# One core, attention layer with feed-forward: x1 kept whole, up projection by row halves, inverse sums spread by TensorE, another order in the feed-forward stage

### What does this kernel compute?

```python
qkv = x @ w_qkv.T + b_qkv            # x [2, 2048, 1024], 32 heads of 32, 8 kv heads
q, k = apply_rope(q), apply_rope(k)
out = softmax(causal(q @ k.T / sqrt(32))) @ v
x = layernorm(x + out @ w_o.T + b_o)
t = x[:, perm].reshape(tokens, 16, 64)          # heads of the feed-forward part
t = einsum('bhd,hdm->bhm', t, up)               # up [16, 64, 256]
t = gelu(t)
t = einsum('bhm,hmd->bhd', t, down)             # down [16, 256, 64]
x = layernorm(x + t.reshape(tokens, 1024)[:, unperm])
```

### What was edited?

- `attend` inverts batch 0's sums later and stores each inverse as three F32R parts that add up to it; `mix` does batch 1's.
- `mix` loads 96 x 512 values of these parts for a chunk and spreads them over the partitions by one matmul for each tile with a 0/1 matrix (`spread`); VectorE multiplies from PSUM. x1 is stored once, as it is.
- The norm centres straight from PSUM and keeps its reciprocal in PSUM; there is no `norm_mean`.
- VectorE cuts the next chunk's a_lo before it adds the last tile of this one. This is the order of before, written at the other side of the loop's edge.
- `feed` loads x1 with two heads on the 128 partitions, ScalarE and VectorE make t_hi and t_lo, and each head's matmuls read 64 rows: three products, high by high, high by low, low by high. The residual is added by VectorE. The norm of chunk c-1 is centred and squared during chunk c, and its root, reciprocal, scaling and scatter follow during chunk c+1. Up to four chunks of x1 are held.

```diff
+def invert(dve, sums, parts, done):
+    dve.reciprocal(sums, sums).then_inc(done, 1)
+    for i in range(3):
+        dve.wait_ge(done, 2 * i + 1)
+        dve.tensor_copy(parts[:, i, :], sums).then_inc(done, 1)
+        if i < 2:
+            dve.wait_ge(done, 2 * i + 2)
+            dve.tensor_tensor(sums, sums, parts[:, i, :].bitcast(F32), ALU.subtract).then_inc(done, 1)
...
     def dve_centre(self, dve, n, z, pieces=range(NPIECE)):
         dve.wait_ge(self.summed, n * 2 + 3)
-        dve.tensor_scalar(self.mean[:, :], self.psum[:, 0, :], 1.0 / D, None, ALU.mult).then_inc(self.centred, 1)
...
+        for i in pieces:
+            dve.scalar_tensor_tensor(out=self.piece(z, i), in0=self.psum[:, 0, :].unsqueeze(1).to_broadcast([P, PIECE, CH]),
+                                     scalar=-1.0 / D, in1=self.piece(z, i), op0=ALU.mult, op1=ALU.add).then_inc(self.centred, 1)
...
-        dve.reciprocal(self.root[:, :], self.root[:, :]).then_inc(self.scaled, 1)
+        dve.reciprocal(self.psum[:, 1, :], self.root[:, :]).then_inc(self.scaled, 1)
...
@@ mix
             def load_inv(c):
-                for k in range(KT):
-                    sp.wait_ge(divided, (c - 1) * KT + k + 1)
-                    sp.dma_start(inv[:, k % IR, :], inv_source(c, k)).then_inc(inv_loaded[k % IR], DMA)
+                if c >= 2:
+                    sp.wait_ge(inv_spread, (c - 1) * KT)
+                sp.dma_start(inv[:, c % 2, :].bitcast(F32),
+                             inv_parts[c // CPB, :, :, (c % CPB) * CH:(c % CPB + 1) * CH].rearrange("a h t -> (a h) t")).then_inc(inv_loaded[c % 2], DMA)
...
+                for i in range(NPIECE):
+                    sp.wait_ge(norm.scaled, norm.scaled_at(c, i))
+                    sp.dma_start(x1[ds(c, 1), i * PIECE * P:(i + 1) * PIECE * P, :].rearrange("c (k p) t -> p (c k) t", p=P),
+                                 norm.piece(z[:, slot, :, :], i)).then_inc(stored, DMA)
...
-                    split(c - 1, behind)
...
-                    dve.tensor_tensor(att[:, k, :], att[:, k, :], inv[:, k % IR, :], ALU.mult).then_inc(divided, 1)
+                    dve.wait_ge(inv_spread, c * KT + k + 1)
+                    dve.tensor_tensor(att[:, k, :], ps_i[:, k % 2, :], att[:, k, :], ALU.mult).then_inc(divided, 1)
...
-                    if past and m >= 5:
-                        split(c - 1, behind, (0, 1) if m == 5 else (2, 3))
+                if more:
+                    cut(c + 1)
+                    add_tile(c, KT - 1, z[:, slot, :, :])
...
+                    pe.matmul(ps_i[:, k % 2, :], heads_of[:, k, :], inv[:, c % 2, :], start=True, stop=True).then_inc(inv_spread, 1)
...
@@ feed, ScalarE
+            for c in range(NCH):
+                behind = x[:, (c - 1) % XS, :, :]
+                for i in range(KT):
+                    for m in range(MT):
+                        gelu(c, i, m)
+                    if c >= 2 and i == 0:
+                        norm.act_root(act, c - 2)
+                    if c + 1 < NCH and i in (2, 3, 6, 7):
+                        upper(c + 1, ((2, 3, 6, 7).index(i),))
+                    if c and 3 <= i < 7:
+                        norm.act_square(act, c - 1, behind, i - 3)
@@ feed, GpSimd
+            for c in range(NCH):
+                if c:
+                    norm.pool_z(pool, c - 1, x[:, (c - 1) % XS, :, :], [KT - 1])
+                norm.pool_z(pool, c, x[:, c % XS, :, :], [1])
+                if c >= 2:
+                    scatter(c - 2)
+                if c:
                     norm.pool_squares(pool, c - 1)
+                if c >= 2:
+                    scattered_chunk(c - 2)
+                norm.pool_z(pool, c, x[:, c % XS, :, :], range(2, KT - 1))
@@ feed, VectorE
+            for c in range(NCH):
+                behind = x[:, (c - 1) % XS, :, :]
+                if c:
+                    add_tile(c - 1, KT - 1)
+                if c >= 2:
+                    norm.dve_invert(dve, c - 2)
+                for i in range(KT - 1):
+                    add_tile(c, i)
+                    if c >= 2 and i < 2:
+                        scale(c - 2, (2 * i, 2 * i + 1))
+                    if c and i in (2, 3):
+                        norm.dve_centre(dve, c - 1, behind, (2 * i - 4, 2 * i - 3))
+                    if c + 1 < NCH and i in (4, 5):
+                        lower(c + 1, (i - 4,))
+                if c + 1 < NCH:
+                    lower(c + 1, (2, 3))
+            norm.dve_invert(dve, NCH - 2)
+            scale(NCH - 2, range(NPIECE))
+            behind = x[:, (NCH - 1) % XS, :, :]
+            add_tile(NCH - 1, KT - 1)
@@ feed, TensorE
+            def up_pair(c, i):
+                if i % PIECE == 0:
+                    pe.wait_ge(t_split, c * NPIECE + i // PIECE + 1)
+                for m in range(MT):
+                    if c * KT + i:
+                        pe.wait_ge(gelu_done, (c * KT + i - 1) * MT + m + 1)
+                    terms = ((up_hi, t_hi), (up_hi, t_lo), (up_lo, t_hi))
+                    for n, (w, t) in enumerate(terms):
+                        for half in range(2):
+                            part = slice(half * FD, (half + 1) * FD)
+                            ins = pe.matmul(ps_u[:, m, half, :], w[part, i, m * P:(m + 1) * P], t[part, c % 2, i, :],
+                                            start=(n == 0), stop=(n == len(terms) - 1), skip_group_check=True)
+                    ins.then_inc(up_ready, 1)
...
-                for half in range(2):
-                    pe.matmul(ps_d[:, i % 2, :], eyes[:, half, :], t_st[:, slot, 2 * i + half, :],
-                              start=(half == 0), stop=False, skip_group_check=True)
...
+            for c in range(NCH):
+                for i in range(KT):
+                    up_pair(c, i)
...
+                    if c and i == 2:
                         norm.pe(pe, c - 1, 0)
+                    if c and i == 7:
+                        norm.pe(pe, c - 1, 1)
+                    if i:
+                        down_pair(c, i - 1)
+                    elif c:
+                        down_pair(c - 1, KT - 1)
```

More of the change, by code:

```diff
@@ L401, in ends_chunk, with attend @@
     return 0 <= x < TOTAL and x % NSTEP + 1 in CHUNK_END
-def attend(nc, qk_halves, v_keys, identity, w_o, perm, wo_hi, wo_lo, att_o, att_l, att_inv):
+INVERSE_STEPS = 6
+def invert(dve, sums, parts, done):
[6 more added lines that the diff above has]
+            dve.tensor_tensor(sums, sums, parts[:, i, :].bitcast(F32), ALU.subtract).then_inc(done, 1)
+def attend(nc, qk_halves, v_keys, identity, w_o, perm, wo_hi, wo_lo, att_o, att_l, inv_parts):
     with ExitStack() as ctx:
@@ L920, in mix @@
         att_loaded = sem("att_loaded")
-        inv_loaded = [sem(f"inv_loaded{i}") for i in range(IR)]
+        inv_loaded = [sem(f"inv_loaded{i}") for i in range(2)]
+        heads_loaded = sem("heads_loaded")
+        heads_ready = sem("heads_ready")
+        inv_spread = sem("inv_spread")
         rows_ready = sem("rows_ready3")
         x_loaded = sem("x_loaded3")
-        first_divided = sem("first_divided")
         divided = sem("divided")
@@ L983, in chunk @@
                     load_att(c + 1)
+                    if c + 1 == CPB:
+                        sp.wait_ge(inverses_out, DMA)
                     load_inv(c + 1)
+                if c == 0:
+                    sp.wait_ge(inverted, INVERSE_STEPS)
+                    sp.dma_start(inv_parts[1].rearrange("a h (q t) -> (h q) a t", t=CH), parts[:, :, :].bitcast(F32)).then_inc(inverses_out, DMA)
                 if past:
@@ L1085, in scale, with cut @@
                     norm.dve_scale(dve, z_of, i)
[L1087 to L1098, removed]
+            divide(0, range(KT))
+            def cut(c):
                 for k in range(KT):
@@ L1101, in chunk @@
                     dve.tensor_tensor(a_lo[:, k, :], att[:, k, :], a_hi[:, k, :].bitcast(F32), ALU.subtract).then_inc(a_split, 1)
-                if past:
-                    add_tile(c - 1, KT - 1, behind)
-                else:
+            def chunk(c, slot, past, more):
+                behind = z[:, (slot - 1) % ZS, :, :]
+                if not past:
+                    cut(c)
                     dve.wait_ge(sums_in, DMA)
-                    dve.reciprocal(sums, sums).then_inc(inverted, 1)
+                    invert(dve, sums, parts, inverted)
                     dve.wait_ge(bias_in, KT * DMA)
@@ L1111, in chunk @@
                         norm.dve_centre(dve, c - 1, behind)
-                    if more and 2 <= m < 6:
-                        divide(c + 1, (2 * m - 4, 2 * m - 3))
+                    if more and 1 <= m < 5:
+                        divide(c + 1, (2 * m - 2, 2 * m - 1))
                     if past and m == 3:
                         scale(c - 1, behind)
-                    if past and m >= 5:
-                        split(c - 1, behind, (0, 1) if m == 5 else (2, 3))
+                if more:
+                    cut(c + 1)
```

(130 more changed lines are left out.)

204 lines of the change are left out of this document (65 added, 139 removed).

### What does the profiler show before the change?

One profiled execution on the slowest core, in us unless ns is written; L12 is line 12 of the kernel. 1 busy time (PEld: TensorE's weight loads), 2 busy tenths in 40 slices (PEclk: granted clock), 3 DMA queues, 4 the chain that ended last, 5 costly groups with the idle time before them and its releaser, 6 DMA issues. The chain is left out here.

```text
span 3652.7 us, 50345 instructions
## 1 busy us (share of the span) xinstructions
PE 3380.5 (93%) x18396; PEld 1982.9 (54%) x18396; DVE 2124.7 (58%) x4460; ACT 1659.4 (45%) x3091; POOL 2162.6 (59%) x1523
## 2 busy tenths in 40 slices
PE   6999997999999999999999999999995888869995
PEld 5888884544444444444444454444443676644442
DVE  3232226766666666666766666666641577653554
ACT  2111110665655655555555565566562222225553
POOL 2444441666666666676676666666664554523776
PEclk9999996999999999999999999999997999989998
DMA  4443434110111111011011021011003445538661
GB/s 149 130 144 116 144 94 137 36 48 22 51 48 37 35 48 48 25 48 51 28 51 45 24 58 47 20 56 48 25 10 108 163 169 196 182 122 180 169 156 75
DMA packets 182758, 305.08 MB, mean 84 GB/s; under 512 B 47088, under 2 KB 55664, under 8 KB 180848
## 3 DMA queue, kind: packets, MB, share of 16 engines
q1 hardware_dynamic: 170864, 264.11, 24.8%
q0 software_dynamic: 11648, 37.76, 3.1%
HBM read 186.47 MB, written 114.29 MB: 82 GB/s over the span
## 5 line engine op out<-in xcount | busy, mean ns | idle before, releaser
L563 ACT ACTIVATE probs<-ps_s 128x512 f32<-128x512 f32 (+3 forms) x2560 | 1211.5, 541 | 796.6 <-PE ps_s L713 688.5
L622 POOL TENSOR_TENSOR pairs<-probs 128x1024 f32<-128x1024 f32 (+2 forms) x640 | 1228.6, 1940 | 500.6 <-ACT probs L563 500.6
L649 DVE TENSOR_REDUCE part_max<-ps_m 128x1 f32<-128x512 f32 x1536 | 971.1, 683 | 343.9 <-PE ps_m L703 341.7
L713 PE MATMUL ps_s<-q_st,k_st 98*128 98x512 f32 (+3 forms) x2560 | 993.0, 400 | 7.8 <-ACT probs L563 6.1
L703 PE MATMUL ps_m<-k_st,q_st 96*128 96x512 f32 (+3 forms) x2560 | 959.5, 398 | 37.9 <-DMA ident<-identity 21.5
L713 PEld LDWEIGHTS ps_s<-q_st,k_st 98*128 98x128 f32 x2560 | 480.7, 189 | 562.9 <-ACT probs L563 264.0
L645 DVE CUSTOM_DVE_ANT_0 scratch<-ps_m,causal 128x128 f32<-128x128 f32 (+3 forms) x1024 | 463.3, 486 | 301.4 <-PE ps_m L703 293.9
L703 PEld LDWEIGHTS ps_m<-k_st,q_st 96*128 96x128 f32 x2560 | 489.4, 193 | 244.5 <-DVE part_max L649 131.5
L724 PE MATMUL ps_o<-probs,v_st 128*32 128x512 f32 (+3 forms) x5120 | 601.8, 542 | 0.5 <-POOL probs L606 0.5
L735 PE MATMUL ps_l<-pairs,ones 128*32 128x512 f32 (+1 forms) x2560 | 307.2, 552 | 0.9 <-POOL pairs L622 0.9
L1139 PE MATMUL ps<-a_hi,wo_hi 128*128 128x512 f32 x512 | 213.6, 417 | 91.6 <-DVE a_lo L1101 90.1
(11 more groups left out here) (91 smaller groups left out, 3454.1 us busy)
## 6 DMA issues: line engine op xcount, KB each, us to landing
qk_halves<-halves SPq DMA_DIRECT2D x160, 256.0 KB
q_st<-qk_halves SPq DMA_DIRECT2D x64, 512.0 KB, 4.9
x_in<-x_chunks SPq DMA_DIRECT2D x8, 2048.0 KB, 11.9
q_st<-qk_halves SPq DMA_DIRECT2D x64, 256.0 KB, 3.6
att_o<-o_sb SPq DMA_DIRECT2D x64, 256.0 KB, 2.4
x_hi<-x_high SPq DMA_DIRECT2D x32, 512.0 KB, 4.9
x_lo<-z SPq DMA_DIRECT2D x32, 512.0 KB, 4.1
t_st<-x_hi SPq DMA_DIRECT2D x32, 512.0 KB, 11.6
```

Of the source, the lines that this page charges most:

```text
L563: act.activation(probs[:, x % RING, j, off:CH], ps_s[:, n % SB, off:CH], ACT.Exp, scale=HD ** -0.5).then_inc(exp_done, 1)
L622: pool.tensor_tensor(pairs[:, x // 2 % 2, heads, off:CH], probs[:, (x - 1) % RING, heads, off:CH], probs[:, x % RING, heads, off:CH], ALU. ...
L649: dve.tensor_reduce(part_max[:, j, t, g:g + 1], ps_m[:, bank, 0:w], AX.X, ALU.max).then_inc(m_used, 1)
L713: pe.matmul(ps_s[:, n % SB, off:CH], k_st[0:ROWS + 2, p % 2, kt * P:(kt + 1) * P], q_st[0:ROWS + 2, c, j, off:CH], start=True, stop=True). ...
```

### What were the times without the change?

| | |
|---|---|
| median of 3 runs | 3656.92 us (3654.42 to 3656.99) |
| the profiled execution's own time | 3654.43 us |
| its span in the profile | 3652.7 us |
| PE busy | 3380.5 us, 93% |
| DVE busy | 2124.7 us, 58% |
| ACT busy | 1659.4 us, 45% |
| POOL busy | 2162.6 us, 59% |
| first and last start of the output projection's matmuls | 2802.4, 3247.2 us |
| first and last start of the up projection's matmuls | 3291.9, 3601.2 us |

### Faster or slower?

New time over old: 0.9755, so faster.

| | before | after |
|---|---|---|
| median | 3656.22 us (4 runs, 3654.42 to 3656.99) | 3565.82 us (4 runs, 3564.05 to 3567.64) |
| the profiled execution's own time | 3654.43 us | 3567.31 us |
| its span | 3652.7 us | 3565.6 us |

The ratio is 0.9755, with a 95% interval of 0.9743 to 0.9766: 90.4 us less. The forecast was 3578 us in a range of 3540 to 3615.

A forecast was written before the change was run, and what follows sets the result against it. The prediction took TensorE's waits for VectorE at chunk boundaries and a GpSimd-TensorE loop in the feed-forward stage as the bounds. Its terms: 3657 - 42 - 5 - 13 - 22 + 5 = 3580 us; forecast 3578, range 3540 to 3615.

The forecast's parts named there:

- the output projection's stage: Stage projecting attention output and normalising: 42 us gained, mainly by ending VectorE's lateness, plus 5 us at its entry.
- The feed-forward stage's terms: Feed-forward stage: 13 us gained on entering, 22 us in the steady state, 5 us lost in the last chunks.
- the steady state: Feed-forward stage: a chunk falls from 39.79 us to near 37, 3 us x 7, say 22 us gained.
- What made VectorE late: Output projection's stage: VectorE waited 66.3 us for broadcast inverses and spent 46.1 us cutting x1; both go.
- The size of the gain at the boundaries: Output projection's stage, seven chunk boundaries: near 55 us of TensorE waiting, less added matmuls of about 2 us a chunk; 42 us gained.
- The entry: Start of the output projection's stage: 5 us gained, as it no longer loads eight broadcasts.
- the 35.6 us wait: Entry of the output projection's stage: up to 35.6 us of TensorE's 90.1 us wait for a_lo.
- The feed-forward stage's entry: Entering the feed-forward stage: half the bytes and no cut before the store save 13 us, after paying for the later cut.
- The 14.66 us load: Entering the feed-forward stage: TensorE was said to wait for this load of 14.66 us.
- the ring: Feed-forward steady state: GpSimd scatters 11 us, squares 9.4, TensorE about 15, one addition 1.4; period near 37 us.
- The end: Last chunks of the feed-forward stage finish later in VectorE's order, costing 5 us.
- The strongest way to slower: Row halves do not overlap, GpSimd's loop takes 46 us a chunk, boundary wait stays: 3687 us; slower had chance 0.05.

### Why was the prediction right, and where it missed?

**The time.** The forecast was 3578 us (its terms add up to 3580); 3565.8 came, 12 us less. Direction, place and main mechanism were right, several terms were not. The largest, the output projection's stage, was put too small: with its entry it gave 80 us where 47 were forecast. The feed-forward stage's terms were put too large: with its entry and its end it gave 5 us where 30 were forecast, and the steady state had the wrong sign. That the total came within 12 us is in part luck, as 33 us on one side and 25 on the other nearly cancel.

**The main cause.** In the output projection's stage VectorE was late at the edges of the chunks, and TensorE waited for a_lo, the low part of the attention output. The change took this wait from 90.1 us to 1.5. With that stage's work rebuilt as it had been and all else as changed, the kernel took 3654.3 us, 4.6 less than the kernel before timed beside it; so about 86 of the 90 us are this stage's.

**What made VectorE late** was, by the forecast, two things: its waits for eight broadcast loads of inverses a chunk and its cutting of x1 in two. Each was put back alone into the changed kernel. The loads cost 26.0 us, of them 17.8 at the stage's entry, and made the products 7.1 us longer, although TensorE's spreading matmuls went with them. The cut cost 10.8 us and left TensorE's wait for a_lo at 1.5 us. Together they cost 58.9 us. VectorE has slack, and each alone mostly fits into it. Even both left the products at 412.9 us of 444.8. Moving the multiplications by the inverses one output tile later, as they had been, cost some 20 us more and brought the wait to 91.6 us; the norm's operands in SBUF and its copied mean another 7, with 6.9 us of waits for GpSimd's sums. The forecast had not named this change of place. Four things share one slack. The loads alone and the cut alone are shown not to be the cause of the waits at the boundaries; the place and the norm's operands were only changed on top of both, so what each of these costs alone stays open.

**The size of the gain at the boundaries**, forecast at 42 us, was too small: the products took 61.9 us less. The forecast took off 55 us of waits and put on 2 us of spreading matmuls a chunk. The waits went, and with them 6.9 us more in which TensorE had waited for GpSimd's sums. And the clock wasn't counted. With a wait at each boundary its mean granted value in the stage was 0.93; without, 0.99. TensorE's busy time for one instruction fell from 0.244 to 0.234 us, over 1620 instructions 16 us: more than the 13 us that the 56 added ones take.

**The entry** of the output projection's stage was put at 5 us and gave 18.2, the term missed by most in proportion. Eight tiles had each waited for a broadcast and a load of att that came one after the other. VectorE before the change (start us, duration us, what, idle before):

```profile
2780.19 0.69 DVE L1095 TENSOR_TENSOR att<-att,norm_squares 128x512 f32<-128x512 f32 x1 [2.79 <-DMA att<-att_o]
2783.70 0.69 DVE L1095 TENSOR_TENSOR att<-att,norm_squares 128x512 f32<-128x512 f32 x1 [2.82 <-DMA att<-att_o]
```

A tile every 3.5 us, eight of them from 2776.7 to 2801.0. After the change, two tiles in 1.65 us:

```profile
2775.65 1.44 DVE L1073 TENSOR_TENSOR att<-ps_i,att 128x512 f32<-128x512 f32 x2 [0.20 <-DMA att<-att_o]
2777.30 1.45 DVE L1073 TENSOR_TENSOR att<-ps_i,att 128x512 f32<-128x512 f32 x2 [0.20 <-PE ps_i L1136]
```

VectorE cuts the first a_lo only behind its eighth multiplication, so TensorE's products wait for all eight: 25.7 us from the first multiplication to the first product before, and 7.2 after (2774.8 to 2782.0). The forecast knew of the 35.6 us wait, but did not divide it by tiles.

**The feed-forward stage's entry** was to give 13 us, by half the bytes and no cut ahead of the store. The gap between the two stages shrank by 3.3 us. The 14.66 us load that the forecast took for TensorE's wait was not what the first matmul waited for. Before the change the up projection started 4 us after that load's start, and TensorE waited 2.63 us for it at the third pair of heads:

```profile
3291.95 0.80 PE L1372 MATMUL ps_u<-t_st,up_hi 128*128 128x512 f32 x1 [29.07 <-DMA t_st<-x_lo]
3302.64 0.50 PE L1372 MATMUL ps_u<-t_st,up_hi 128*128 128x512 f32 x1 [2.63 <-DMA t_st<-x_lo]
```

Now, behind a load of 8.18 us, ScalarE's copies to t_hi take 3.90 us and VectorE's cut follows. The two halves of the term come apart in the runs: with the cut of x1 and its double store put back alone, the gap was 48.0 us (49.1 with the stage's whole work rebuilt). So leaving them out gave 6.6 us, and the new load with the cut behind it cost 3.3, against 44.7 us before. The first chunk does run at the pace of its matmuls, a pair every 3.46 us where it was 4.38, and takes 7.4 us less.

**The feed-forward steady state** is the step that failed: the forecast said "near 37 us" a chunk for a ring in which GpSimd and TensorE wait for each other, and 22 us gained in seven chunks. It was 41.09 us against 39.79, a loss, in the five chunks that run at this pace. The row halves overlap, as assumed: a pair's twelve matmuls in 1.58 us. Of the ring, two legs were put too short, and the cure sits in where TensorE waits: at the eighth pair, with work behind it that doesn't need the sum. GpSimd's own view of one period (start us, duration us, what, idle before):

```profile
3399.80 1.27 POOL L830 TENSOR_TENSOR norm_total<-norm_total,x 128x512 f32<-128x512 f32 x1 [1.77 <-DVE x L1317]
3407.92 1.29 POOL L827 TENSOR_TENSOR norm_total<-x 128x512 f32<-128x512 f32 x1 [6.85 <-DVE x L1317]
3409.37 1.06 POOL L1276 DMA_INDIRECT out_dram<-x,rows  x1 [0.16 <-issue]
...
3419.37 1.29 POOL L827 TENSOR_TENSOR norm_total<-norm_squares 128x512 f32<-128x512 f32 x1
```

and TensorE's:

```profile
3389.70 2.07 PE L846 MATMUL norm_psum<-norm_total,ones 128*128 128x512 f32 x2 [7.50 <-POOL norm_total L830]
3391.70 3.33 PE L1374 MATMUL ps_d<-act_out,w_dn 128*64 128x512 f32 x8
3396.54 1.94 PE L1374 MATMUL ps_d<-act_out,w_dn 128*64 128x512 f32 x8
```

TensorE stands 7.50 us for the squares and then needs 3407.92 - 3389.70 = 18.2 us until GpSimd can go on, where 15 were forecast. The lower clock makes some 2.3 us of it: at a granted clock of 0.54 from 3389.7 to 3395.0, the norm's two matmuls took 2.07 us (1.13 later in the chunk) and the next eight 3.33 (1.94 later). In the view of windows (length, busy us and instructions of each engine, granted clock, DMA share, GB/s):

```profile
3389.70:3395.00 5.30, 5.30 (x12) 1.31 (x12) 0.00 (x0) 0.00 (x0) 4.76 (x5) 0.54 0.97 340
3395.00:3405.00 10.00, 9.55 (x56) 4.35 (x54) 9.67 (x7) 8.75 (x9) 3.99 (x3) 1.00 0.07 28
```

GpSimd meanwhile stood 6.85 us. Then come its one addition and 10.0 us of scatters (11 forecast), and 11.4 us of squares, where 9.4 were forecast. This 9.4 had been read off the wrong rows: what starts at 3483.99 in the kernel before is six additions of z, and the squares are seven:

```profile
3483.99 1.41 POOL L812 TENSOR_TENSOR norm_total<-z 128x512 f32<-128x512 f32 x1
3485.54 7.79 POOL L815 TENSOR_TENSOR norm_total<-norm_total,z 128x512 f32<-128x512 f32 x5
```

Each engine waits for the other in turn. With TensorE's one matmul on the squares moved to the second pair of the next chunk, the kernel took 3539.8 us and the period was 37.08 us.

**The end** got 9.2 us longer, for 5 forecast: two chunks finish there, one behind the other. The last chunk's up projections are done 9.2 us sooner in return.

**The strongest way to slower** that the forecast named had the halves one after the other and a GpSimd ring of 46 us; the halves did overlap, and the ring grew to 41.09. It also had the boundary wait stay because a_hi is a single buffer. The single buffer cost nothing: TensorE's only wait left for a_lo, 1.5 us, is at the entry, as a_hi and a_lo are made while it still works on the last output tile.

### What carries over to other kernels?

An engine with slack hides a load, a cut and a detour one at a time; put one of them back alone and it seems worth little (here 26.0 and 10.8 us, but 58.9 together), so test the sum before calling any of them cheap. Where two engines wait for each other once in a chunk, the ring's length sets the period, and not either engine's work; put the waiting instruction behind independent work of its own queue. At a stage's entry count serial loads by the tile: 3.5 us was small, but eight of them stood ahead of the first product.

### What did the runs show of the hardware?

- Two matmuls on separate halves of the rows (64x128 stationary, 64x512 moving, each pair to two PSUM banks) take one step: twelve in 1.58 us, 0.26 us a pair (the chain's row of 1.58 us counts nine of a pair's twelve). The Trainium skill, "TensorEngine Tiling (Array Packing)", Key Properties, says that different tiles can run in parallel; the trace agrees.
- VectorE's 128x1024 subtraction with both inputs in SBUF took a mean of 1797 ns (t_lo), and 1703 for the cut of x1 put back; with one input in PSUM, 1218. The shortest of all three kinds took 1.21 us; those with an input in PSUM stayed between 1214 and 1225 ns, those of t_lo went up to 2880. GpSimd's 128x512 additions took 1.26 us at the least and up to 2.19 in the changed kernel. The Trainium skill, "SBUF — State Buffer", "SBUF: two separate sides", says that a VectorE instruction with two SBUF inputs and a GpSimd one that reads SBUF hold the same pair of ports in turn; the lengthening of both in the trace agrees with it. So do the eight multiplications with both inputs in SBUF at the entry before the change, ahead of GpSimd's additions: they took 692 to 693 ns each, where those during the stage took 681 to 2264. No run here took the overlap alone away.
- After 7.5 us without work TensorE's next eight down matmuls took 3.33 us where the same eight take 1.94: part of them ran at the lower of the two clock levels (1.2 and 2.4 GHz). The mean granted clock was 0.88 in the steady state with this wait in each chunk, 0.95 with two waits of 2.3 and 2.5 us in its place, and 1.00 in the kernel before.
